# FP4 feed-forward block: the down product one block later and in halves, the up product in its own bank, a gate ring of three banks

## The edit

The down product of block b - 2 stands in block b, half of it between the third and the fourth gate group and half behind the fourth. The up product has the bank pU, and the gate groups a ring of three. The product of gate and up and its split are done in the next block. What is left of a group (product 10, down 9 and 10, squares, RMS, the addition of y) moves into blocks 0 and 1 of the following round, with lag 2. The squares have a buffer of their own, and the low weights are stored without the gate's part, which has none. The schedule of mix_1 to mix_9 and the loads and stores stay as they are.

```diff
@@ -914,8 +914,9 @@
     NG = T // (GT * P)
     GB = B // NG
     U = 2
-    USES = 60
-    assert FB * (DB + 1) + GT <= USES and USES % 4 == 0
+    RING = 3
+    USES = FB * DB + GT
+    assert USES % RING == 0
...
         gamma, beta = m.sbuf("gamma_bc", [P, D]), m.sbuf("beta_bc", [P, D])
         XT = [m.sbuf(f"x3T_{s}", [P, U, DB, GT * P], F32R) for s in ("hi", "lo")]
         H = m.sbuf("h3", [P, 2, GT * P])
+        squares = m.sbuf("y_squares", [P, 2, D])
...
-        pR = [m.psum(f"p3R{i}") for i in range(4)]
+        pR = [m.psum(f"p3R{i}") for i in range(RING)]
+        pU = m.psum("p3U")
...
         def ring(use):
-            return pR[use % 4]
+            return pR[use % RING]
+
+        def parity(slot, b):
+            return (slot * FB + b) % 2
+
+        def two_blocks_ago(eng, sem, n, b):
+            if b >= 2:
+                wait_item(eng, sem, n, per=FB, of=b - 2)
+            else:
+                wait_item(eng, sem, n, back=1, per=FB, of=FB - 2 + b)
...
+        def last_block(body, b):
+
+            if b:
+                return 1, lambda n, slot: body(n, slot, b - 1)
+            return 2, lambda n, slot: body(n, slot, FB - 1)
 
...
-            def hidden(n, slot, b):
-                h = b % 2
-                wait_item(dve, first_ready, n, per=FB, of=b)
-                for g in range(1, DB):
-                    wait_item(dve, group_ready, n, per=FB * DB, of=b * DB + g)
-                    if g > 1:
-                        wait_item(dve, gate_ready, n, per=FB * (DB - 1), of=b * (DB - 1) + g - 2)
-                    dve.scalar_tensor_tensor(out=H[:, h], in0=ring(b * (DB + 1) + g)[:], scalar=gate_s[:, b * DB + g:b * DB + g + 1],
-                                             in1=H[:, h], op0=ALU.mult, op1=ALU.add).then_inc(gate_ready, 1)
-
-            def hidden_2(n, slot, b):
-                h = b % 2
+            def gate_group(n, slot, b, g):
+                h = parity(slot, b)
+                if g == 1:
+                    wait_item(dve, first_ready, n, per=FB, of=b)
+                else:
+                    wait_item(dve, gate_ready, n, per=FB * (DB - 1), of=b * (DB - 1) + g - 2)
+                wait_item(dve, group_ready, n, per=FB * DB, of=b * DB + g)
+                dve.scalar_tensor_tensor(out=H[:, h], in0=ring(b * DB + g)[:], scalar=gate_s[:, b * DB + g:b * DB + g + 1],
+                                         in1=H[:, h], op0=ALU.mult, op1=ALU.add).then_inc(gate_ready, 1)
+
+            def product(n, slot, b):
+                h = parity(slot, b)
                 wait_item(dve, silu_ready, n, per=FB, of=b)
                 wait_item(dve, gu_ready, n, per=FB, of=b)
-                dve.tensor_tensor(H[:, h], H[:, h], ring(b * (DB + 1) + DB)[:], ALU.mult).then_inc(h_ready, 1)
+                dve.tensor_tensor(H[:, h], H[:, h], pU[:], ALU.mult).then_inc(h_ready, 1)
+
+            def h_part(n, slot, b):
+                h = parity(slot, b)
                 wait_item(dve, h_hi, n, per=FB, of=b)
                 dve.tensor_tensor(HT[1][:, h], H[:, h], HT[0][:, h].bitcast(F32), ALU.subtract).then_inc(h_lo, 1)
...
@@ -1195,14 +1218,19 @@
             early = {1: range(0, 2), 4: range(2, 3), 8: range(3, 4)}
             stages = []
             for b in range(FB):
-                stages.append((1, lambda n, slot, b=b: hidden(n, slot, b)))
+                stages.append(last_block(product, b))
+                stages.append((1, lambda n, slot, b=b: gate_group(n, slot, b, 1)))
+                stages.append((1, lambda n, slot, b=b: gate_group(n, slot, b, 2)))
+                stages.append(last_block(h_part, b))
+                stages.append((1, lambda n, slot, b=b: gate_group(n, slot, b, 3)))
+                if b == 1:
+                    stages.append((2, add_y))
                 stages.append((1, first_group(weights, b + AHEAD)))
                 if b in between:
                     stages.append((0, between[b]))
-                stages.append((1, lambda n, slot, b=b: hidden_2(n, slot, b)))
                 if b in early:
                     stages.append((0, first_chunks(weights, early[b])))
-            run_pipeline(dve.Fori, NG, U, 2, stages + [(0, x_part), (1, add_y), (0, first_chunks(weights, LATER))])
+            run_pipeline(dve.Fori, NG, U, 2, stages + [(0, x_part), (0, first_chunks(weights, LATER))])
...
         @block.scalar
         def _(act):
             def first_scaled(n, slot, b):
-                h = b % 2
                 wait_item(act, group_ready, n, per=FB * DB, of=b * DB)
                 if isinstance(n, int) and n == 0 and b == 0:
                     act.wait_ge(gate_s_ready, 1)
-
-                if b >= 2:
-                    wait_item(act, h_lo, n, per=FB, of=b - 2)
-                else:
-                    wait_item(act, h_lo, n, back=1, per=FB)
-                    wait_item(act, squared, n, back=1, per=GT)
-                act.activation(H[:, h], ring(b * (DB + 1))[:], ACT.Copy,
+                two_blocks_ago(act, h_lo, n, b)
+                act.activation(H[:, parity(slot, b)], ring(b * DB)[:], ACT.Copy,
                                scale=gate_s[:, b * DB:b * DB + 1]).then_inc(first_ready, 1)
 
             def silu(n, slot, b):
-                h = b % 2
+                h = parity(slot, b)
                 wait_item(act, gate_ready, n, per=FB * (DB - 1), of=b * (DB - 1) + DB - 2)
                 act.activation(H[:, h], H[:, h], ACT.Silu).then_inc(silu_ready, 1)
+
+            def h_part(n, slot, b):
+                h = parity(slot, b)
                 wait_item(act, h_ready, n, per=FB, of=b)
-
-                if b >= 2:
-                    wait_item(act, down_done, n, per=FB, of=b - 2)
-                else:
-                    wait_item(act, down_done, n, back=1, per=FB)
+                two_blocks_ago(act, down_done, n, b)
                 act.activation(HT[0][:, h], H[:, h], ACT.Copy).then_inc(h_hi, 1)
 
...
             stages = [(0, first_chunks(w_hi, range(LATER[0])))]
             for b in range(FB):
                 stages.append((1, lambda n, slot, b=b: first_scaled(n, slot, b)))
+                stages.append(last_block(h_part, b))
                 stages.append((1, lambda n, slot, b=b: silu(n, slot, b)))
+                if b == 0:
+                    stages.append((2, squares_of))
                 stages.append((1, first_group(w_hi, b + AHEAD)))
-            run_pipeline(act.Fori, NG, U, 2, stages + [(0, x_part), (1, squares_of), (0, first_chunks(w_hi, LATER))])
+            run_pipeline(act.Fori, NG, U, 2, stages + [(0, x_part), (0, first_chunks(w_hi, LATER))])
 
         @block.tensor
         def _(pe):
-            def gate_up(n, slot, b):
-                if b == 0:
+            def gate(n, slot, b, groups):
+                if b == 0 and groups[0] == 0:
                     wait_item(pe, x_hi, n, per=GT)
                     wait_item(pe, x_lo, n, per=GT)
                 if isinstance(n, int) and n == 0:
                     wait_item(pe, gate_w_ready, b)
-                for g in range(DB):
-
-                    if b and g < DB - 1:
-                        wait_item(pe, gate_ready, n, per=FB * (DB - 1), of=(b - 1) * (DB - 1) + g)
-                    elif b:
-                        wait_item(pe, h_ready, n, per=FB, of=b - 1)
+                for g in groups:
+                    before, group = divmod(b * DB + g - RING, DB)
+                    if before >= 0 and group == 0:
+                        wait_item(pe, first_ready, n, per=FB, of=before)
+                    elif before >= 0:
+                        wait_item(pe, gate_ready, n, per=FB * (DB - 1), of=before * (DB - 1) + group - 1)
                     for part in (0, 1):
-                        mm = pe.matmul(ring(b * (DB + 1) + g)[:], gate_w(0, g, b, 0), XT[part][:, slot, g],
+                        mm = pe.matmul(ring(b * DB + g)[:], gate_w(0, g, b, 0), XT[part][:, slot, g],
                                        start=part == 0, stop=part == 1)
                     mm.then_inc(group_ready, 1)
+
+            def up(n, slot, b):
                 if isinstance(n, int) and n == 0:
                     wait_item(pe, whi_ready, b, per=BCH - 1)
                     wait_item(pe, wlo_ready, b, per=BCH - 1)
-                wait_item(pe, first_ready, n, per=FB, of=b)
+                if b:
+                    wait_item(pe, h_ready, n, per=FB, of=b - 1)
+                else:
+                    wait_item(pe, h_ready, n, back=1, per=FB)
                 for g in range(DB):
-                    mm = split_matmul(pe, ring(b * (DB + 1) + DB)[:], [gate_w(s, g, b, 1) for s in (0, 1)],
+                    mm = split_matmul(pe, pU[:], [gate_w(s, g, b, 1) for s in (0, 1)],
                                       [x[:, slot, g] for x in XT], g == 0, g == DB - 1)
                 mm.then_inc(gu_ready, 1)
 
-            def down(n, slot, b):
+            def down(n, slot, b, tiles):
+                h = parity(slot, b)
```

(57 more changed lines are left out.)

## The computation

```python
def _L1_ffn_ref(x, gate_up_packed, gate_up_scales, down_packed, down_scales):
    I = gate_up_packed.shape[0] // 2
    w_gu = _dequant_fp4(gate_up_packed, gate_up_scales, GROUP_SIZE)   # GROUP_SIZE = 128
    w_down = _dequant_fp4(down_packed, down_scales, GROUP_SIZE)
    gate_up = jnp.einsum('bsh,oh->bso', x, w_gu)
    gate, up = (gate_up[..., :I], gate_up[..., I:])
    h = jax.nn.silu(gate) * up
    y = jnp.einsum('bsi,hi->bsh', h, w_down)
    rms = jnp.sqrt(jnp.mean(y * y, axis=-1, keepdims=True) + EPS)
    return y / rms
...
    x = x + jnp.tanh(g_xattn[0]) * _L0_xattn_ref(_layernorm(x, axis=-1), ctx_2048, ctx_2048)
    x = x + jnp.tanh(g_ffn[0]) * _L0_ffn_ref(_layernorm(x, axis=-1), L0_ffn_gate_w, L0_ffn_up_w, L0_ffn_down_w)
    x = x + jnp.tanh(g_xattn[1]) * _L1_xattn_ref(_layernorm(x, axis=-1), ctx_2048, ...)
    x = x + jnp.tanh(g_ffn[1]) * _L1_ffn_ref(_layernorm(x, axis=-1), L1_ffn_gate_up_packed, ...)
```

## Baseline

| | |
|---|---|
| Median of three runs | 2462.05 us (2457.9 to 2462.54) |
| The profiled execution's own time, its span | 2461.18 us, 2459.1 us |
| TensorE busy, VectorE busy, whole span | 86%, 72% |
| TensorE busy, VectorE busy, 2100 to 2200 us | 92.65 us, 72.65 us |
| Granted clock, 2100 to 2200 us | 1.00 |
| First square of y, first group and last group | 1800.2 us, 2447.43 us |
| From one start to the next of 128x512 matmuls in a row | 0.23 us |

### Its profile

The page is one execution under the profiler, slowest core; times in us unless marked ns, Lnnn a source line. Parts: engine busy times, 40 slices in busy tenths (PEclk is TensorE's granted clock), DMA queues, the critical chain, the costliest instruction groups (busy, mean ns, idle before and its releaser), DMA issues. The chain is left out here.

```text
span 2459.1 us, 29085 instructions
## 1 busy us (share of the span) xinstructions
PE 2119.2 (86%) x9458; PEld 1713.7 (70%) x9458; DVE 1771.1 (72%) x2888; ACT 609.3 (25%) x1087; POOL 794.6 (32%) x674
## 2 busy tenths in 40 slices
PE   4565656589999999999999999945789989999998
PEld 3454545368888888888888888834567767767776
DVE  6989897766777677776777677657767767767754
ACT  4444443411111111111111111102222222222222
POOL 4767675633333333333333333312200000000000
PEclk8777777899999999999999999977899999999999
DMA  4343431000000000000000000012110010010000
GB/s 158 94 134 101 132 102 64 18 1 18 18 9 17 17 17 13 13 17 17 13 13 17 17 14 12 9 56 69 36 43 18 26 43 16 29 43 17 19 18 17
DMA packets 55087, 92.85 MB, mean 38 GB/s; under 512 B 4403, under 2 KB 16819, under 8 KB 54980
## 3 DMA queue, kind: packets, MB, share of 16 engines
q1 hardware_dynamic: 54980, 91.62, 11.6%
HBM read 66.41 MB, written 25.20 MB: 37 GB/s over the span
## 5 line engine op out<-in xcount | busy, mean ns | idle before, releaser
L851 POOL TENSOR_TENSOR h_quantised<-h_quantised,rounders 128x512 f32<-128x512 f32 x128 | 165.7, 1294 | 621.8 <-DVE h_quantised L557 621.8
L801 DVE TENSOR_TENSOR h_quantised<-h_quantised,pUp 128x512 f32<-128x512 f32 x128 | 87.8, 686 | 251.2 <-ACT h_quantised L756 251.2
L1174 DVE SCALAR_TENSOR_TENSOR h<-p3R,gate_scales,h 128x512 f32<-128x512 f32 x264 | 198.2, 751 | 78.2 <-ACT h L1265 64.6
L756 ACT ACTIVATE h_quantised<-pGate 128x512 f32<-128x512 f32 x128 | 76.6, 599 | 679.0 <-PE pHT L723 667.3
L111 PE MATMUL pY<-downT_hi,hT_hi 128*128 128x512 f32 x512 | 211.5, 413 | 1.6 <-DVE hT_lo L814 1.6
L111 PE MATMUL pGate<-gate_upT_hi,xT_hi 128*128 128x512 f32 x512 | 202.9, 396 | 1.5 <-DVE xT_lo L819 1.5
L111 PE MATMUL pScores<-q_hi,k_hi 128*128 128x512 f32 x128 | 67.2, 525 | 157.5 <-DVE q_lo L399 124.3
L111 PE MATMUL pY<-downT_hi,hT_lo 128*128 128x512 f32 x512 | 201.1, 393 | 0.0
L111 PE MATMUL pY<-downT_lo,hT_hi 128*128 128x512 f32 x512 | 200.9, 392 | 0.0
L111 PE MATMUL pGate<-gate_upT_lo,xT_hi 128*128 128x512 f32 x512 | 200.1, 391 | 0.0
L111 PE MATMUL pGate<-gate_upT_hi,xT_lo 128*128 128x512 f32 x512 | 200.0, 391 | 0.0
(11 more groups left out here) (170 smaller groups left out, 5237.0 us busy)
## 6 DMA issues: line engine op xcount, KB each, us to landing
x_tiles<-in_x SPq DMA_DIRECT2D x16, 512.0 KB, 3.5
ctx_tiles<-in_ctx SPq DMA_DIRECT2D x16, 512.0 KB, 4.0
ctx_transposed<-in_ctxT SPq DMA_DIRECT2D x16, 512.0 KB, 4.9
w_tiles<-in_gate_up_w SPq DMA_DIRECT2D x16, 512.0 KB, 6.4
x_after_attention<-x_tiles SPq DMA_DIRECT2D x16, 512.0 KB, 7.4
x_tiles<-x_after_attention SPq DMA_DIRECT2D x32, 256.0 KB, 2.7
x_after_mx_ffn<-x_tiles SPq DMA_DIRECT2D x32, 256.0 KB, 2.0
x_groups<-x_after_mx_ffn SPq DMA_DIRECT2D x8, 1024.0 KB, 5.5
```

Of the source, the lines that this page charges most:

```text
L756: act.activation(V[:, c % 2], pG[c % 2][:], ACT.Silu).then_inc(silu_ready, 1)
L801: dve.tensor_tensor(V_, V_, pU[c % 2][:], ALU.mult).then_inc(h_ready, 1)
L851: pool.tensor_tensor(V_, V_, M[:], ALU.subtract).then_inc(sub, 1)
L1174: dve.scalar_tensor_tensor(out=H[:, h], in0=ring(b * (DB + 1) + g)[:], scalar=gate_s[:, b * DB + g:b * DB + g + 1], in1=H[:, h], op0=ALU.m ...
```

## On the chip

Slower: a run takes 0.76% more time than it did.

The changed kernel takes 2479.53 us (median of 5, 2473.64 to 2481.33); the kernel before took 2460.41 us beside it (median of 5, 2457.9 to 2462.54). The ratio is 1.0076, 95% interval 1.0062 to 1.0090: slower by 19 us. The profiled execution has a span of 2478.8 us.

A forecast was written before the change was run, and what follows sets the result against it. TensorE was taken to set the pace of the steady FP4 stage. Six groups at +5.6 us give +34 us, less about 3 us in the last and 10 us in the first: +21 us, 2483 us, range 2464 to 2502.

The forecast's parts named there:

- TensorE sets the pace: Steady FP4 stage: TensorE bounds it, one group of tokens taking 92.5 us before the change.
- its waits could nearly all be taken away: TensorE in the FP4 stage: waits for gate sums and hidden product, 5.7 us a group, nearly all go.
- The round trip: VectorE between addition of y and first statistics: store and reload of the input buffer take 10.1 us, now waited whole.
- a standstill of 10.3 us: TensorE, each round: up 2 waits 10.3 us for product 1, held behind the reload on VectorE.
- about 1 us at the turn of the input: Each group: about 1 us more at the turn, counted beside the 10.3 us wait.
- 5.7 us of removed waits: TensorE, each group: 5.7 us of waits removed, set against 11.3 us added.
- TensorE's work behind the last gate sum of block 1: Up 1, the gate of block 2 and down 0 keep TensorE busy until about 6.5 us.
- VectorE's side of the count: After gate sum 3 of block 1: addition 3.0, round trip 10.1, statistics 3.0, product 0.7, together 16.8 us.
- First and last group: About 3 us back in the last group, 10 us in the first, whose up product skips ScalarE's weight copies.
- The other side of the prediction: Round trip hides behind queued work, 5 us a group waited, first group saves 15 us: about 2444 us; faster 0.10.

## Looking back

### Why the prediction was right

**The main cause.** The change moved the addition of y into block 1 of the following round, directly ahead of the first statistics of the mixing layer on VectorE. These read the input buffer that the addition has just released, and it has to be stored (issued at 2096.52) and loaded again (issued at 2100.95, landed at 2106.6). VectorE stood still for 10.24 us with the next product behind it, and TensorE waited 11.6 us for that product, in each of six rounds. With this one move alone made in the kernel before, the kernel took 2502.8 us, 42.7 us more. With the whole change kept and the mixing layer, which begins with the statistics, one block later it took 2434.3 us, two blocks later 2395.7 us: the time falls with the wait for the product (11.6, 4.1 and 0 us), and at 0 the changed kernel is 2.6% faster than the kernel before.

**What bounds the stage.** The prediction held that TensorE sets the pace and that its waits could nearly all be taken away. This was so: in the changed kernel with the mixing two blocks later, where nothing stands still, a round takes 84.6 us, of which TensorE is busy 84.0 us. Before it took 557.4 / 6 = 92.9 us.

**The round trip.** It was read as 10.1 us from the end of the addition to the start of the statistics, from a trace in which 7 us of it were filled with other work. The changed kernel shows 2106.59 - 2096.35 = 10.24 us. The Trainium skill (DMA: Bandwidth & Descriptors, section "Rules for kernel authors") advises to issue a DMA early, compute, and wait on its semaphore late; the change did the opposite, and the trace agrees with the advice, as the same transfers cost VectorE 2.81 us of idle time in the round shown before and 10.24 us after.

**The sizes.** The prediction's count for one round was a standstill of 10.3 us and about 1 us at the turn of the input, less 5.7 us of removed waits: +5.6 us. Measured: +6.8 us a round (+40.6 us in six, where +34 had been forecast). Three terms were off.

- TensorE's work behind the last gate sum of block 1 was put at 6.5 us, with up product 1 in it. In the changed kernel that up product is at its last matmul by then, and what is left behind it ends 2098.69 - 2093.45 = 5.2 us later. VectorE's side of the count, 16.8 us, was right (2110.17 - 2093.45 = 16.7 us), so the wait is 11.5 us in this round and not 10.3 us. At the turn TensorE waits 0.6 us, not 1 us.
- The low clock behind the standstill was left out; it takes 2.5 us in the round read here. Over the six rounds the changed kernel, against the same kernel with the mixing two blocks later, has (75.6 - 3.8) / 6 = 12.0 us more idle time of TensorE a round and (522.4 - 504.0) / 6 = 3.1 us more busy time, together 15.0 us that the standstill costs.
- The removed side was larger too: a round came down by 92.9 - 84.6 = 8.3 us without the standstill. Of this 5.8 us is idle time of TensorE, as forecast; 2.4 us is busy time of the same matmuls (518.6 us in six rounds before, 504.0 us without the waits), which the count had left out; the granted clock was 0.99 before and 1.00 without the waits, and what else is in it was not separated.

So 15.0 us were added and 8.3 us removed, where 11.3 and 5.7 us had been forecast.

**First and last group.** Forecast were -10 and -3 us; measured, with the moved products counted in their own group, -12.7 and -5.7 us. For the first group the prediction's reason was that the up product no longer waits behind ScalarE's weight copies. The traces agree. Before, TensorE waited 14.3 us in this group for ScalarE's first scaling, up to 2.2 us at a time, and the scaling stands behind three weight copies:

```profile
1725.96 0.61 ACT L1300 ACTIVATE fp_w_hi<-fp_bytes 128x512 fp32r<-128x512 fp8e5 x1
1726.47 1.13 ACT L1305 ACTIVATE fp_w_hi<-fp_values 128x512 fp32r<-128x512 f32 x2
1727.51 0.67 ACT L1265 ACTIVATE h<-p3R,gate_scales 128x512 f32<-128x512 f32 x1
```

After, the up product does not wait for the scaling at all, and the gate groups wait 6.7 us for it. From mark to mark TensorE's idle time fell from 20.0 to 14.0 us, and its mean granted clock rose from 0.89 to 0.95. The idle time is 5.9 of the 12.7 us; the other 6.8 us are shorter busy time, which the prediction did not count. What the low weights' missing gate part is worth in it was not separated.

**The sum.** +21 us was predicted on 2462 us, +19.1 us measured. The direction and the mechanism were right. That the number came this near is partly luck: the rounds cost 6.6 us more than forecast, the first and the last group gave back 5.4 us more, and the stages ahead, which the change does not touch, ended 2.3 us earlier in the profiled execution. The other side of the prediction, that the round trip might hide behind queued work, did not occur, since in VectorE's order nothing was queued between the addition and the statistics.

### What to carry to other kernels

When a stage is moved to a later round, look at what its result releases (a buffer, a store, a reload) and at where the first user of that stands in the same engine's order of work. The time between the two on that engine should be at least the round trip. Here, with a round trip of 10.2 us, TensorE still waited 4.1 us with one block of 7.7 us between and no longer with two, and this distance alone decided between 0.8% slower and 2.6% faster.

The reordering has to be judged with its schedule adapted. With the mixing one block later, six rounds of the old and of the new order took the same (544.6 and 544.9 us), as the new order still had its wait of 4.1 us. With two blocks the new order took 507.8 us. The old order was not run with two.

### What was not expected of the hardware

The clock did not need the long standstill to fall. In the changed kernel with the statistics one block later TensorE was idle for only 3.98 us, and its granted clock still fell to 0.50, the level of 1.2 GHz; the next matmuls start 0.42 to 0.43 us apart:

```profile
2088.06 0.79 PE L111 MATMUL p3U<-x3T_hi,fp_w_hi 128*128 128x512 f32 x1 [3.98 <-DVE h L1201]
2088.66 0.63 PE L111 MATMUL p3U<-x3T_lo,fp_w_hi 128*128 128x512 f32 x1
2089.08 0.63 PE L111 MATMUL p3U<-x3T_hi,fp_up_down_w_lo 128*128 128x512 f32 x1
```

Even in the kernel before, after a wait of 3.39 us and a few matmuls, the slice from 1917 to 1921 us shows 0.61:

```profile
1914.81 0.50 PE L1329 MATMUL p3R<-x3T_hi,fp_w_hi 128*128 128x512 f32 x1 [3.39 <-DVE h L1181]
```

```profile
1917.00:1921.00 4.00, 4.00 (x13) 3.16 (x12) 3.47 (x7) 0.63 (x1) 0.00 (x0) 0.61 0.01 2
```

That round took 95.4 us where its neighbours took 92.0 and 92.2 us; about half of the difference is longer waiting, and the other half is busy time (87.4 us against 85.9 us). With short waits only (at most 0.6 us listed), in the changed kernel with the statistics two blocks later, all six rounds took 84.6 to 84.7 us, at a granted clock of 1.00.
